# A decoder layer in one kernel: the first keys over 256 tokens, and the low parts of weights shared by two engines

**Profile.** One profiled execution on the slowest core, in us unless ns is written; L12 is line 12 of the kernel. 1 busy time (PEld: TensorE's weight loads), 2 busy tenths in 40 slices (PEclk: granted clock), 3 DMA queues, 4 the chain that ended last, 5 costly groups with the idle time before them and its releaser, 6 DMA issues.

```text
span 753.5 us, 12965 instructions
## 1 busy us (share of the span) xinstructions
PE 682.1 (91%) x4608; PEld 546.9 (73%) x4608; DVE 437.3 (58%) x1167; ACT 423.4 (56%) x1025; POOL 291.9 (39%) x340
## 2 busy tenths in 40 slices
PE   4999699999999899998888687998999696799998
PEld 4997577798777678786656575676787474688886
DVE  5685478776877536566868655243336779831112
ACT  4235387878787757698785755563314772412320
POOL 2066754534443444464304601418414022425520
PEclk9999799999999999999999799999999897999999
DMA  7605755562445724325452220406225361423102
GB/s 241 226 30 184 238 175 170 169 192 84 137 124 179 220 53 127 109 72 165 150 149 60 97 68 2 139 1 223 67 80 191 112 202 49 141 70 112 43 15 98
DMA packets 43824, 93.49 MB, mean 124 GB/s; under 512 B 5488, under 2 KB 5872, under 8 KB 42224
## 3 DMA queue, kind: packets, MB, share of 16 engines
q1 hardware_dynamic: 40176, 76.94, 30.8%
q0 software_dynamic: 3584, 15.73, 8.5%
HBM read 72.72 MB, written 19.92 MB: 123 GB/s over the span
## 4 chain that ended last, share of the span: by engine, by line
PE 64%; DVE 13%; ACT 8%; POOL 6%; issue 5%; DMA 4%; DVEq 0%; ACTq 0%
PE dense L1026 40%; PE probt L920 7%; PE score L908 5%; PE pv L935 5%; PE score L1026 3%; POOL w_lo L1575 3%; DVE stats L1307 2%; ACT prob_all L1110 2%; PE probt L892 1%; ACT stage L1066 1%; ACT w_hi L1070 1%; DMA stage<-in_w_o 1%; DVE prob_all L1356 1%; PE misc L944 1%; DVE ln_s L831 1%
## 5 line engine op out<-in xcount | busy, mean ns | idle before, releaser
L1026 PE MATMUL dense<-w_hi,act_t 128*128 128x512 f32 (+1 forms) x684 | 229.0, 397 | 18.5 <-POOL w_lo L1575 5.9
L1263 DVE CUSTOM_DVE_ANT_0 prob_all<-score,mask_sb 128x128 f32<-128x128 f32 (+3 forms) x256 | 123.2, 487 | 130.0 <-PE score L908 128.1
L1575 POOL TENSOR_TENSOR w_lo<-stage,w_hi 128x512 fp32r<-128x512 f32 x85 | 111.5, 1319 | 216.3 <-ACT w_hi L1070 216.2
L1110 ACT ACTIVATE prob_all<-prob_all,neg_max 128x128 f32<-128x128 f32 (+3 forms) x256 | 142.8, 558 | 44.6 <-DVE neg_max L1263 43.4
L1026 PEld LDWEIGHTS dense<-w_hi,act_t 128*128 128x128 f32 x684 | 130.6, 196 | 44.6 <-issue 8.0
L1026 PE MATMUL dense<-act_t,w_hi 128*128 128x512 f32 x408 | 140.3, 426 | 4.3 <-POOL w_lo L1575 2.6
L1026 PE MATMUL dense<-w_lo,act_t 128*128 128x512 f32 (+1 forms) x372 | 136.6, 388 | 1.6 <-ACT w_lo L1075 1.4
L920 PE MATMUL probt<-ident_sb,prob_all 128*128 128x128 f32 x640 | 113.8, 277 | 4.6 <-ACT prob_all L1119 4.0
L908 PE MATMUL score<-k_stack,q_stack 96*128 96x128 f32 (+3 forms) x256 | 90.7, 359 | 7.5 <-DMA q_stack<-rope_dram 4.9
L1119 ACT ACTIVATE prob_all<-probt 128x128 f32<-128x128 f32 (+3 forms) x160 | 68.7, 429 | 50.9 <-PE probt L920 50.3
L1070 ACT ACTIVATE w_hi<-stage 128x512 fp32r<-128x512 f32 x117 | 71.3, 622 | 44.1 <-PE dense L1026 30.7
(11 more groups left out here) (156 smaller groups left out, 895.6 us busy)
## 6 DMA issues: line engine op xcount, KB each, us to landing
q_stack<-rope_dram POOLq DMA_DIRECT2D x16, 768.0 KB, 7.6
stage<-in_w_qk SPq DMA_DIRECT2D x40, 256.0 KB, 2.9
rope_dram<-act_t SPq DMA_DIRECT2D x40, 256.0 KB, 3.2
stage<-in_w_o SPq DMA_DIRECT2D x32, 256.0 KB, 2.9
stage<-in_ctx_kv SPq DMA_DIRECT2D x24, 256.0 KB, 3.0
stage<-in_w_org SPq DMA_DIRECT2D x24, 256.0 KB, 2.8
xres<-in_x SPq DMA_DIRECT2D x8, 512.0 KB, 6.4
prob_all<-in_x SPq DMA_DIRECT2D x8, 512.0 KB, 6.1
```

The costliest lines, as they stand in the source:

```text
L1026: last = engine.matmul(dst, lhs, rhs, start=(k == 0 and c == 0), stop=(k == g.kts - 1 and c == len(pairs) - 1))
L1110: engine.activation(prob[:, u % P_SLOTS, 0:length], prob[:, u % P_SLOTS, 0:length], ACT.Exp, bias=neg_max[:, m:m + 1], scale=-1.0, accum_o ...
L1263: engine.tensor_tensor_reduce(prob[:, u % P_SLOTS, 0:length], score_bank[u % 2][:, 0:length], mask_sb[:, S - length:S], -1.0, HIGHEST, ALU ...
L1575: engine.tensor_tensor(slot_lo(p, 0, NW), raw_of(p), slot_hi(p, 0, NW).bitcast(F32), ALU.subtract).then_inc(g_piece, 1)
```

**Starting point.**

| What | Value |
| --- | --- |
| Time, median of 3 runs (lowest, highest) | 755.93 us (753.75, 756.32) |
| Profiled execution: time, span | 755.29 us, 753.5 us |
| TensorE matmul / VectorE / ScalarE / GpSimd busy | 682.1 / 437.3 / 423.4 / 291.9 us |
| TensorE busy, 15 to 45 us | 30.0 of 30 us |
| TensorE busy, 65 to 75 and 75 to 110 us | 9.07 of 10 and 28.26 of 35 us |
| TensorE and VectorE busy, 110 to 200 us | 89.74 and 65.82 of 90 us |
| TensorE and VectorE busy, 400 to 500 us | 82.99 and 55.55 of 100 us |
| TensorE and VectorE busy, 620 to 650 us | 19.98 and 27.79 of 30 us |
| Low part of a piece (128 x 512): GpSimd, VectorE | 1,319 and 680 ns |
| First value tile on TensorE (24 matmuls) | from 12.05 to 17.3 us |

**Reference program.**

```python
# x: (2, 512, 1024), ctx_4096: (2, 1024, 1024), all float32
x = x + attn(_layernorm(x), w_qkv, b_qkv, w_o, b_o)    # rotary positions, causal softmax, 32 heads of 32
x = x + fake_quant(_layernorm(x), s1, z1) @ fake_quant(ctx_4096, s2, z2)
x = x + ffn(_layernorm(x), W_org, lora_down, lora_up, lora_keys, Wq)

def attn(x, w_qkv, b_qkv, w_o, b_o):
    q, k, v = split(x @ w_qkv.T + b_qkv)               # 1024, 256 and 256 columns
    q, k = apply_rope(q), apply_rope(k)
    p = softmax(where(causal, q @ k.T / sqrt(32), -1e20))
    return (p @ v) @ w_o.T + b_o

def ffn(x, W_org, lora_down, lora_up, lora_keys, Wq):
    coeffs = softmax(x.mean(axis=1) @ Wq.T @ lora_keys.T / sqrt(128))    # 8 experts of rank 64
    return x @ W_org.T + sum_e(coeffs[e] * (x @ lora_down[e]) @ lora_up[e])
```

**Patch.** The first keys go over two token tiles (256 tokens) in one matmul, after every second value tile, in place of one tile (128 tokens) each. The transpositions of token tiles 1 and 3 come behind the steps of the slot before. Odd pieces of weights have their low part made on VectorE in every product, and the chains of small operations of the last layer norm of the second sequence are made by GpSimd for tiles 0 and 2 and by VectorE for 1 and 3. For the token tiles of the third layer norm the low part is made ahead of the token sum, and several delays that the plan assumes are different.

```diff
+LATE_SUM_US = 3.0
-CHAINS_ON_VECTOR = ((1, 0), (2, 1), (3, 1))
+CHAINS_ON_VECTOR = [(which, b, t) for which, b in ((1, 0), (2, 1)) for t in range(NT)] + [(3, 1, 1), (3, 1, 3)]
...
-        ks = [self.add("k", 0, c, self.TILES, KD, P, 4) for c in range(2)]
+        ks = [self.add("k", 0, c, [0, 1], KD, P, 4) for c in range(2)]
+        self.token_ends = [0]
         for t in range(NT):
-            for g in [v] + ks:
-                self.add_tile(g, t)
-        self.token_steps = len(self.steps) // NT
+            self.add_tile(v, t)
+            for g in ks if t % 2 else []:
+                self.add_tile(g, t // 2)
+            self.token_ends.append(len(self.steps))
...
-            now += 7.0
+            now += 9.0 if t % 2 else 4.0
...
     def on_vector(self, p):
-        return p < 8 and p % 2 == 1 or piece["kind"] == "q" and piece["b"] == 0 and piece["nb"] < 4 or piece["kind"] == "out" and p % 2 == 1 or piece["kind"] == "base" and piece["b"] == 0 and piece["nb"] == 0 and p % 2 == 1
+        return piece["kind"] == "q" and piece["b"] == 0 and piece["nb"] < 4 or p % 2 == 1
...
     def first_norms(self):
-                at = NT + 2 + 8 * t + 4 * half
+                at = NT + 8 + 8 * t + 4 * half
...
     def due_norms(self, j, now, unit):
-        if self.sums and self.past(j, ("centre", self.sums[0][2]), 1, now, 0.6):
+        if self.sums and self.past(j, ("centre", self.sums[0][2]), 1, now, 0.6 if unit else LATE_SUM_US):
...
     def turn_free(self, j, now, unit, other=False):
+        if unit and (j - self.first_unit_slot - PV_LAG) % (NT * GROUP) == NT * GROUP - 1:
+            return False
         if other or not self.turned:
             return True
-        return self.past(j, self.turned[-1], 3 if unit else 1, now, 2.0)
+        return self.past(j, self.turned[-1], 2 if unit else 1, now, 2.6)
...
         if g.kind == "base":
-            return self.past(j, ("tokens", 3, g.b, n, k // 4), 1, now, 0.8)
+            return self.past(j, ("tokens", 3, g.b, n, k // 4), 2 if self.units_in(j) else 1, now, 1.6)
...
             def needs(g, n, k):
-                if g.kind == "v" or g.kind == "k" and g.b == 0:
+                if g.kind == "v":
                     e.wait_ge(v_xt, low_no(1, g.b, n, k // 4) + 1)
+                elif g.kind == "k" and g.b == 0:
+                    e.wait_ge(v_xt, low_no(1, 0, 2 * n + 1, k // 4) + 1)
...
-                    cols = m if g.b == 0 and g.kind == "k" else slice(0, S)
+                    cols = slice(2 * n * P, 2 * (n + 1) * P) if g.b == 0 and g.kind == "k" else slice(0, S)
...
-                    dst = score_bank[g.nb][:, n * P:(n + 1) * P]
+                    dst = score_bank[g.nb][:, 2 * n * P:2 * (n + 1) * P]
...
-                    if j < NT - 1 and s == first + plan.token_steps // 2:
+                    if j == 1 and s == first + 2 * KD:
                         for half in range(2):
                             turn_tokens(1, 0, j + 1, half)
...
                     step(s)
+                if j in (0, 2):
+                    for half in range(2):
+                        turn_tokens(1, 0, j + 1, half)
...
             def tokens_low(which, b, t, half):
                 e.wait_ge(a_xt, turned_no(which, b, t, half) + 1)
+                engine.tensor_tensor(lo, src, hi.bitcast(F32), ALU.subtract).then_inc(v_xt, 1)
                 if which == 3:
                     if b:
                         e.wait_ge(v_route, 2)
                     engine.tensor_reduce(tok_sum[:, t, 4 * half:4 * half + 4], src, AX_X, ALU.add).then_inc(v_sums, 1)
-                engine.tensor_tensor(lo, src, hi.bitcast(F32), ALU.subtract).then_inc(v_xt, 1)
```

More of the change, by code:

```diff
@@ L208, in cut @@
         for t in range(NT):
-            self.note_steps(t, range(self.token_steps * t, self.token_steps * (t + 1)))
+            self.note_steps(t, range(*self.token_ends[t:t + 2]))
             self.at.append(now)
             self.due(t, now, False)
-            now += 7.0
-        s, credit = self.token_steps * NT, 0.0
+            now += 9.0 if t % 2 else 4.0
+        s, credit = self.token_ends[NT], 0.0
         self.first_norms()
@@ L669, in norm_no @@
         def norm_no(which, b, t):
-            order = [(1, 0), (1, 1), (2, 0), (3, 0), (2, 1), (3, 1)]
-            mine = (which, b) in CHAINS_ON_VECTOR
-            return NT * sum((o in CHAINS_ON_VECTOR) == mine for o in order[:order.index((which, b))]) + t
+            order = [(w, c, n) for w, c in ((1, 0), (1, 1), (2, 0), (3, 0), (2, 1), (3, 1)) for n in range(NT)]
+            mine = (which, b, t) in CHAINS_ON_VECTOR
+            return sum((o in CHAINS_ON_VECTOR) == mine for o in order[:order.index((which, b, t))])
         def turned_no(which, b, t, half):
@@ L881, in turn_tokens @@
                 elif which == 3:
-                    e.wait_ge(v_xt, low_no(3, 1, t - 1, half) + 1)
+                    e.wait_ge(v_sums, sums_no(1, t - 1, half) + 1)
                 elif which == 2:
@@ L893, in turn_tokens @@
                 last.then_inc(t_xt, 1)
-                if not own and which != 2:
-                    misc_free.append((v_xt, low_no(which, b, t, half) + 1))
+                if not own and which == 3:
+                    misc_free.append((v_sums, sums_no(b, t, half) + 1))
                 elif not own and half:
@@ L1080, in normalise @@
                 src, dst = residual[b][:, t, :], xnorm[:, t % 2, :]
-                e.wait_ge(v_norm if (which, b) in CHAINS_ON_VECTOR else g_norm, norm_no(which, b, t) + 1)
+                e.wait_ge(v_norm if (which, b, t) in CHAINS_ON_VECTOR else g_norm, norm_no(which, b, t) + 1)
                 if which == 1:
@@ L1309, in norm_stats @@
                     wait_ln()
-                    if (which, b) not in CHAINS_ON_VECTOR:
+                    if (which, b, t) not in CHAINS_ON_VECTOR:
                         engine.bn_aggr(mean_var[:, t, :], stats[:, t, :, :]).then_inc(v_stats, 1)
@@ L1565, in norm_chain @@
             def norm_chain(which, b, t):
-                if (which, b) in CHAINS_ON_VECTOR:
+                if (which, b, t) in CHAINS_ON_VECTOR:
                     return
```

**Forecast.** TensorE was taken as the limit where the change acts first (17 to 50 us), VectorE from 620 to 650 us; 3.5 + 2.5 + 2 - 1 = 7 us gained, giving 749 us, range 741 to 756.

**After the run.** The edit saved 1.6% of the run time.

The changed kernel took 742.63 us (median of 4 runs, 741.21 to 743.91) against 754.84 us before in the same comparison: 12.2 us less, ratio 0.9839 with a 95% interval of 0.9804 to 0.9873. The profiled executions are 13.7 us apart (spans 739.8 and 753.5 us). The forecast named the right direction, but 749 us, a gain of 7 us.

The account below looks back on a forecast made before the run.

Parts of the forecast that it names:

- the alternation with VectorE: After 75 us, making low parts alternately on GpSimd and VectorE at best halves TensorE's 8.5 us wait: 2.5 us gained.
- its load: Some fifty more subtractions of 0.68 us on VectorE, which also makes the maxima of the scores: 1 us lost.
- The norms and the order of low part and sum: Late in the kernel, two chains on GpSimd and the low part ahead of the sum give about 2 us.
- the two waits of 4.8 and 3.8 us near the end: Late in the kernel TensorE waits 4.8 and 3.8 us for layer norms; VectorE is the limit from 620 to 650.
- The keys: First keys over 256 tokens: 96 matmuls, 11.7 us for 21.2, so 9.5 us less TensorE work; 3.5 us left.
- The stand ahead of value tile 1: After the first value tile nothing is ready: TensorE stands about 4 us, and 2 us before value tile 3.
- the strongest way to the other side: Value tile 1 slow after idling (5 us, not 2.9), and VectorE delaying maxima 4 us or more: about 760 us.
- carried on: The front's 3.5 us gain persists, since all that follows waits for weight slots held by first values and keys.
- the third term: The 2 us in the sum, for two chains moved to GpSimd and the low part ahead of the sum.

**Why the direction was right and the gain was 12.2 us where 7 were forecast.**

- **The main cause.** The 12.2 us are two gains less a loss. The larger gain is that of the turning rule: the halves of the first sequence's token tiles are transposed (turned) closer together between the score units, and the dense layer's steps are laid two slots after their tokens. This rule alone took the kernel before from 755.0 to 739.1 us; with the rule taken out of the changed kernel the time was 753.6 us, and nothing of the gain was left. Before, the eight turns were stretched over 55.4 us, and TensorE, which walks its slots in order, stood between them: 15.8 to 17.6 of each 20 us busy, at a granted clock of 0.91 to 0.93; with the rule alone the turns take 40.8 us, and TensorE is busy 18.7 to 19.3 us of each 20 at 1.00. Most of this needs both halves of the rule: the closer turns alone gave 5.9 us (748.9 us). The second gain is that of the norms, the tokens' low part and the context sums (12.5 us alone), and the loss that of the shared low parts (12.0 us in place).
- **The step that failed.** The forecast had no term for the turning rule. It stood in the change as a condition and two altered distances, and was put at nothing without a reason; it measured 15.9 us alone and 11.0 us in place.
- **The low parts.** The forecast gave 2.5 us for the alternation with VectorE and took off 1 us for its load, a net gain of 1.5 us. Here the sign was wrong. Alone the alternation made the kernel 11.7 us slower, and the changed kernel without it takes 730.7 us, 12.0 us less. The forecast halved a wait for GpSimd (8.5 us), but with the low parts alone this wait was 9.8 us. It looked for the load in the maxima only, where operations of VectorE for tokens and corrections stand behind each subtraction too: TensorE's waits for the three grew from 12.4 to 22.3 us. A second cause is in the plan, which counts such a piece as made a slot later, so that in the changed kernel the down product starts 262 slots after the first score unit's instead of 256. The two were not run apart.
- **The length of a subtraction.** The low part on VectorE was priced at 0.68 us, and some fifty of them were to be added. By the plan there are 44 more (76 where 32 were), and 0.68 us is the shortest: in the kernel before the median was 693 ns, but the mean 959 ns. In the changed kernel the mean is 895 ns and the longest 2,808 ns, that one beside a GpSimd addition. A copy of 64 x 4 elements took 2.26 us beside a GpSimd addition and 0.16 us beside an idle GpSimd. The Trainium skill, "SBUF — State Buffer", section "Who interferes with whom", says that VectorE and GpSimd share one pair of ports under an exclusive lock; the trace agrees, with these 2.26 against 0.16 us. The kernel before has this slow copy as well (2.27 us), so it is no price of the shared low parts alone.
- **The norms and the order of low part and sum.** The forecast gave 2 us for making two of the last norm's chains on GpSimd and the tokens' low part ahead of their sum. Together with the later context sums they gave 12.5 us alone (742.3 us). The forecast priced only the two waits of 4.8 and 3.8 us near the end; by the traces 5.1 us come from the dense layer between the score units, where of the three only the earlier low part acts, and a wait of 5.2 us at the late context sum is gone. How the 12.5 us divide over the three is open.
- **The keys.** The forecast took 9.5 us of matmul time off and kept 3.5 us of it at the end. The first part holds: 120 ns for a matmul of 256 columns where two of 128 took 222. The stand ahead of value tile 1 was put at 4 us and was 1.4 + 1.9 us around the turns; in the changed kernel's trace 2.8 us were left at the end of the keys. But alone the change of the keys gave no time that can be measured (754.3 us, ratio 0.9974 to 1.0023). What was named as the strongest way to the other side, a slow value tile 1 after the stand, took place in that run's trace: 5.5 us at a granted clock of 0.50 (1.2 GHz), against 3.2 us at 1.00 (2.4 GHz) in the changed kernel's. The Trainium skill, "TensorE: Matmul & The Clock Gate", section "What's actually happening", says that TensorE falls to 1.2 GHz after idling; of four traces with this stand three agree (0.50, 0.50 and 0.66 in the 5 us after it), and that of the changed kernel does not (1.00). The forecast also let the gain be carried on, because all that follows waits for weight slots. Instead, the keys' lead of 1.5 us had gone by the first score unit, which waited 5.5 us for the transfer of the rotated queries (4.9 us before).
- **The sum.** The forecast came to 7 us out of 3.5, 2.5, 2 and -1. Alone, turning, the rest, keys and low parts gave 15.9, 12.5, 0.7 (within noise) and -11.7 us, 17.4 in all; together 12.2. So the parts overlap by 5 us. The low parts have no share in that: all but them gave 24.1 us where 29.1 is the sum, and their loss is the same alone and in place. The overlap lies in the dense layer's first half, where both the turning rule and the earlier low part shorten the waits of its steps for tokens: 4.4 us before, 2.6 us with the second gain alone, none with the turning rule alone. That 7 us was the right direction and came near 12.2 is luck: against the parts alone the forecast missed 15.9 us of gain, had the third term 10.5 us too small, the low parts 13.2 us and the keys 2.8 us too high, and left out the overlap of 5 us. These errors largely cancel.

**What to carry to other kernels.**

When a plan sets the order of all engines, read a change of its distances and conditions as a change of the kernel: list which slots the next tile waits for, and compare them with the stretch in which TensorE stands and its granted clock falls. Moving work to an engine that is 58% busy isn't free when other engines wait for the short operations behind it; price it by what stands behind each operation, by its mean length in the trace and not its shortest, and look whether the plan moves with it. Run each part alone and each part left out: here that found a kernel 12 us faster than the change as a whole.

**What the runs showed of the hardware that was not expected.**

- A VectorE copy of 64 x 4 elements took 2.26 us beside a GpSimd addition of 128 x 1024 (2.34 us), and 0.16 us with GpSimd idle; it ended within 0.1 us of the addition. A subtraction of 128 x 512 beside the next additions took 2.81 us, where the median is 0.69.
- After nearly the same stand (3.3 us in one trace and 2.9 us in another, with 1.1 us of transposes in it, both ending at 21.5 to 21.6 us) the granted clock from 22 to 27 us was 1.00 in the one and 0.50 in the other.
- In fp32r, 48 matmuls of 128 columns with their weight loads took 5.31 us (111 ns each) and 24 of 256 columns 2.88 us (120 ns each): half the width saves 8% of the time.
